# A tokenizer's padded image: staged through a stage of its own in DRAM instead of kept in SBUF

## What was changed

A new stage, `pad_image`, runs ahead of the tokenizer. It zeroes a whole padded tile in SBUF, loads the four images into its inside, stores both halves to a new DRAM tensor `xpad` and waits for the stores. The tokenizer loses its `img` tile, its border memsets and its image loads; its patch DMAs read the same windows from `xpad` in DRAM. The 21 loads of weights and biases are issued by SyncE ahead of the patches, where ScalarE issued them before.

```diff
--- before.py
+++ after.py
@@ -101,6 +101,32 @@
         return Done(self.sem(name), lead)
 
 
+def pad_image(nc, sems, A):
+
+    with ExitStack() as ctx:
+        m = Place(nc, "pad", ctx, sems)
+        img = m.sb("img", [128, 2, PW, PW])
+        zeroed, loaded, stored = m.sem("zeroed"), m.sem("loaded"), m.sem("stored")
+        block = ctx.enter_context(nc.Block())
+
+        @block.vector
+        def _(dve):
+            dve.memset(img[:], 0.0).then_inc(zeroed, 1)
+
+        @block.sync
+        def _(sp):
+            sp.wait_ge(zeroed, 1)
+            for h in range(2):
+                for s in range(2):
+                    sp.dma_start(img[C * s:C * s + C, h, 1:1 + IMG, 1:1 + IMG],
+                                 A["x"][2 * h + s]).then_inc(loaded, 16)
+            sp.wait_ge(loaded, 64)
+            for h in range(2):
+                sp.dma_start(A["xpad"][2 * h:2 * h + 2].rearrange("b c n -> (b c) n"),
+                             img[:, h, :, :].rearrange("p a b -> p (a b)")).then_inc(stored, 16)
+            sp.wait_ge(stored, 32)
+
+
 def tokenize(nc, sems, A):
 
     NT, RING, NPR = 5, 2, B // 2
@@ -110,7 +136,6 @@
         w1, w3 = m.sb("w1", [128, NT, C]), m.sb("w3", [128, NT, C])
         w2, b2 = m.sb("w2", [128, NT * 128]), m.sb("b2", [128, NT])
         b1, b3 = m.sb("b1", [128, 1]), m.sb("b3", [128, 1])
-        img = m.sb("img", [128, NPR, PW * PW])
         left, right = m.sb("left", [128, B, 10 * PW]), m.sb("right", [128, B, 10 * PW])
 
         h1 = m.sb("h1", [128, 2, CH])
@@ -119,8 +144,7 @@
         psH = [m.bank(f"psH{i}") for i in range(2)]
         psS = [ctx.enter_context(nc.psum_tensor(f"tok_psS{i}", [128, 2, 512], F32)) for i in range(RING)]
         psO = [m.bank(f"psO{i}") for i in range(2)]
-        w_in, zeros, border = m.sem("w_in"), m.sem("zeros"), m.sem("border")
-        img_in = [m.sem(f"img_in{t}") for t in range(NPR)]
+        w_in, zeros = m.sem("w_in"), m.sem("zeros")
         patches_in = [m.sem(f"patches_in{t}") for t in range(NPR)]
         h0_out = [m.sem(f"h0_out{t}") for t in range(NPR)]
         hidden_mm, hidden, h0_done = m.done("hidden_mm"), m.done("hidden"), m.done("h0_done")
@@ -141,21 +165,25 @@
 
         @block.sync
         def _(sp):
-            sp.wait_ge(border, 4)
-            for t in range(NPR):
-                for s in range(2):
-                    sp.dma_start(img[C * s:C * s + C, t, :].rearrange("c (r w) -> c r w", w=PW)[:, 1:1 + IMG, 1:1 + IMG],
-                                 A["x"][2 * t + s]).then_inc(img_in[t], 16)
+            for k in range(NT):
+                r = slice(128 * k, 128 * k + rows[k])
+                sp.dma_start(w1[0:rows[k], k, :], A["tok_W1"][r, :]).then_inc(w_in, 16)
+                sp.dma_start(w3[0:rows[k], k, :], A["tok_W3"][r, 0:C]).then_inc(w_in, 16)
+                sp.dma_start(b2[0:rows[k], k:k + 1], A["tok_b2"][r, :]).then_inc(w_in, 16)
+            for s in range(2):
+                half = slice(C * s, C * s + C)
+                sp.dma_start(w2[half, :], A["tok_W2"][0:C, :]).then_inc(w_in, 16)
+                sp.dma_start(b1[half, :], A["tok_b1"]).then_inc(w_in, 16)
+                sp.dma_start(b3[half, :], A["tok_b3"]).then_inc(w_in, 16)
             with sp.Fori(0, NJ) as j:
                 for t in range(NPR):
                     prods.wait_free(sp, j * STEPS + (t * NT + NT - 1))
-                    sp.wait_ge(img_in[t], 32)
                     base = j * (ROWS * PW)
-                    for s in range(2):
+                    for b in (2 * t, 2 * t + 1):
                         for tile, lo, off, ln in ((left, 0, 0, 580), (left, 64, 1, 579),
                                                   (right, 0, 2, 578), (right, 64, PW + 2, 520)):
-                            sp.dma_start(tile[lo:lo + 64, 2 * t + s, 0:ln],
-                                         img[C * s:C * s + C, t, bass.ds(base + off, ln)]).then_inc(patches_in[t], 16)
+                            sp.dma_start(tile[lo:lo + 64, b, 0:ln],
+                                         A["xpad"][b][:, bass.ds(base + off, ln)]).then_inc(patches_in[t], 16)
 
         @block.tensor
         def _(pe):
@@ -203,16 +231,6 @@
             for d in (hidden, gates, h0_done):
                 d.start(act)
             act.preload_act_table_set("sigmoid_and_others")
-            for s in range(2):
-                half = slice(C * s, C * s + C)
-                act.dma_start(b1[half, :], A["tok_b1"]).then_inc(w_in, 16)
-                act.dma_start(w2[half, :], A["tok_W2"][0:C, :]).then_inc(w_in, 16)
-                act.dma_start(b3[half, :], A["tok_b3"]).then_inc(w_in, 16)
-            for k in range(NT):
-                r = slice(128 * k, 128 * k + rows[k])
-                act.dma_start(w1[0:rows[k], k, :], A["tok_W1"][r, :]).then_inc(w_in, 16)
-                act.dma_start(w3[0:rows[k], k, :], A["tok_W3"][r, 0:C]).then_inc(w_in, 16)
-                act.dma_start(b2[0:rows[k], k:k + 1], A["tok_b2"][r, :]).then_inc(w_in, 16)
             act.wait_ge(w_in, NW)
 
             def relu(j, t):
@@ -243,10 +261,6 @@
         @block.vector
         def _(dve):
             prods.start(dve)
-            edges = img[:].rearrange("p t (r w) -> p t r w", w=PW)
-            for row in (0, PW - 1):
-                dve.memset(edges[:, :, row, :], 0.0).then_inc(border, 1)
-                dve.memset(edges[:, :, 1:PW - 1, row], 0.0).then_inc(border, 1)
             dve.memset(w3[64:128, NT - 1, :], 0.0).then_inc(zeros, 1)
             dve.memset(gated[64:128, NT - 1, :, :], 0.0).then_inc(zeros, 1)
             with dve.Fori(0, NJ) as j:
@@ -2330,6 +2344,7 @@
         nc.clear_and_free_semaphores(sems)
         nc.all_engine_barrier()
 
+    run(pad_image)
     run(tokenize)
     run(layer_norm, "ln1", "h0", "hn", ("norm1_g", "norm1_b"), 2)
     run(scan_inputs)
@@ -2379,7 +2394,7 @@
     return out
 
 
-SCRATCH = {"h0": (C, T), "hn": (C, B * (L + 4)), "mamba": (E, 5, T), "yz": (E, T), "vals": (B * HEADS, 128, NKT * (HD + 1)),
+SCRATCH = {"xpad": (B, C, PW * PW), "h0": (C, T), "hn": (C, B * (L + 4)), "mamba": (E, 5, T), "yz": (E, T), "vals": (B * HEADS, 128, NKT * (HD + 1)),
            "att": (B * HEADS, HD + 1, L), "w": (1, T)}
```

## The program it belongs to

```python
def _L0_tok_ref(x, W1, b1, W2, b2, W3, b3):
    t = _unfold3x3(x)                      # zero padding 1: [B, 56*56, 64*9]
    h1 = jax.nn.relu(jnp.einsum('bld,dc->blc', t, W1) + b1)
    s = jax.nn.sigmoid(jnp.einsum('blc,cd->bld', h1, W2) + b2)
    out = jnp.einsum('bld,dc->blc', t * s, W3) + b3
    return out
```

## Where the time went without the edit

| | before |
|---|---|
| median of 3 runs | 5100.59 us (5095.54 to 5106.55) |
| the profiled execution | 5106.55 us, span 5104.9 us |
| PE, DVE, ACT, POOL busy, share of the span | 80%, 76%, 61%, 48% |
| DMA | 257.56 MB, mean 50 GB/s |
| first matmul of the tokenizer | 33.41 us |
| first issue of the next stage | 243.26 us |
| mean granted TensorE clock | 0.847 of full speed |

### One profiled run, no edit

One profiled execution on the slowest core, in us unless ns is written; L12 is line 12 of the kernel. 1 busy time (PEld: TensorE's weight loads), 2 busy tenths in 40 slices (PEclk: granted clock), 3 DMA queues, 4 the chain that ended last, 5 costly groups with the idle time before them and its releaser, 6 DMA issues. The chain is left out here.

```text
span 5104.9 us, 85604 instructions
## 1 busy us (share of the span) xinstructions
PE 4102.0 (80%) x23932; PEld 1227.0 (24%) x23932; DVE 3863.5 (76%) x4445; ACT 3091.1 (61%) x6227; POOL 2457.4 (48%) x1993
## 2 busy tenths in 40 slices
PE   6866677777777766996389999999999999999878
PEld 2233111111111112443122222222222222222223
DVE  2368799999999951664588888888888888888425
ACT  3367455555555546213167877777777777778744
POOL 0022799999999950000034444444444444444411
PEclk9988566666666678997589999999999999999978
DMA  6356211111101130002411111111111111111011
GB/s 113 77 172 233 64 44 43 30 44 44 43 29 44 43 82 10 0 1 55 115 39 31 39 43 43 38 30 41 43 42 32 37 43 43 40 30 39 14 32 30
DMA packets 159297, 257.56 MB, mean 50 GB/s; under 512 B 56560, under 2 KB 126174, under 8 KB 158622
## 3 DMA queue, kind: packets, MB, share of 16 engines
q1 hardware_dynamic: 129098, 184.81, 13.3%
q0 software_dynamic: 24960, 66.32, 4.3%
q10 hardware_dynamic: 4820, 1.22, 0.2%
HBM read 157.20 MB, written 78.00 MB: 46 GB/s over the span
## 5 line engine op out<-in xcount | busy, mean ns | idle before, releaser
L1858 DVE TENSOR_REDUCE sb_att_pm<-att_ps_m 128x2 f32<-128x784 f32 (+10 forms) x1920 | 1874.3, 1026 | 389.1 <-PE att_ps_m L1817 331.0
L1840 ACT ACTIVATE sb_att_prob<-att_ps_s 128x448 f32<-128x448 f32 (+5 forms) x3744 | 1699.8, 535 | 596.2 <-PE att_ps_s L1788 515.0
L1788 PE MATMUL att_ps_s<-sb_att_qb,sb_att_kb 64*128 64x448 bf16 (+5 forms) x3744 | 927.8, 355 | 137.5 <-ACT sb_att_prob L1840 57.8
L1803 PE MATMUL att_ps_o<-sb_att_prob,sb_att_vh 128*32 128x448 f32 (+5 forms) x7488 | 1003.0, 541 | 0.0
L900 DVE TENSOR_TENSOR_SCAN sb_scan_h<-scan_ps_dt,sb_scan_last,sb_scan_drive 128x448 f32<-128x448 f32 x896 | 963.7, 1131 | 0.6 <-ACT scan_ps_dt L864 0.6
L932 POOL TENSOR_TENSOR sb_scan_ch<-sb_scan_h,sb_scan_mid 128x896 f32<-128x896 f32 x448 | 921.0, 2080 | 0.4
L864 ACT ACTIVATE scan_ps_dt<-scan_ps_dt,sb_scan_a_neg 128x448 f32<-128x448 f32 x896 | 506.9, 604 | 568.3 <-PE scan_ps_dt L838 568.1
L1883 POOL TENSOR_TENSOR sb_att_low<-sb_att_o,sb_att_one 64x448 f32<-64x448 f32 x224 | 208.5, 931 | 1154.3 <-ACT sb_att_o L1847 1154.3
L1817 PE MATMUL att_ps_m<-sb_att_kb,sb_att_qb 64*128 64x392 bf16 (+10 forms) x3840 | 621.7, 353 | 151.4 <-DVE sb_att_pm L1858 78.6
L838 PE MATMUL scan_ps_dt<-sb_scan_dtq,sb_scan_sel 96*128 96x448 bf16 x896 | 355.6, 493 | 224.5 <-DVE sb_scan_h L900 223.7
L1788 PEld LDWEIGHTS att_ps_s<-sb_att_qb,sb_att_kb 64*128 64x128 bf16 x3744 | 276.0, 93 | 984.6 <-ACT sb_att_prob L1840 875.0
(11 more groups left out here) (279 smaller groups left out, 4024.3 us busy)
## 6 DMA issues: line engine op xcount, KB each, us to landing
sb_att_qb<-mid_q_rows SPq DMA_DIRECT2D x768, 49.0 KB
sb_scan_mid<-mid_mamba SPq DMA_DIRECT2D x28, 896.0 KB
mid_mamba<-sb_inp_res POOLq DMA_DIRECT2D x28, 672.0 KB, 6.2
mid_dt_parts<-sb_inp_parts POOLq DMA_DIRECT2D x28, 672.0 KB, 6.8
sb_att_kb<-mid_k_rows SPq DMA_DIRECT2D x128, 147.0 KB
sb_att_kb<-mid_k_rows SPq DMA_DIRECT2D x128, 98.0 KB
sb_scan_dtq<-mid_dt_parts SPq DMA_DIRECT2D x84, 112.0 KB
sb_scan_duq<-mid_dt_parts SPq DMA_DIRECT2D x84, 112.0 KB
```

The source lines that it names most:

```text
L1788: mult = pe.matmul(ps_s[s][:, live:CH], kb2[rows, p, k0:k0 + KT], qb2[rows, p, q0 + live:q0 + CH], start=True, stop=lo >= hi)
L1803: mult = pe.matmul(ps_o[32 * k:32 * k + 32, live:CH], vh[:, h, VW * kt:VW * kt + 32], prob[:, s, k, live:CH], start=kt < 4, stop=kt >= n_t ...
L1840: act.activation(prob[:, s, kt % 4, live:CH], ps_s[slot(p, tile, NT, NS)[0]][:, live:CH], ACT.Exp).then_inc(exps.sem, 1)
L1858: dve.tensor_reduce(pm[:, h, t, 2 * k:2 * k + 2], ps_m[s][:, :, 0:w], AX_X, ALU.max).then_inc(max_read.sem, 1)
```

## Expected

The prediction took the tokenizer's loop as matmul-bound; serial work ahead of it moves the first matmul from 33.4 to 68 us, +34.6 us less at most 3 of loop waits, giving 5135 us, range 5120 to 5152.

## Timing with the edit

New time over old: 1.0052, so slower.

| | before | after |
|---|---|---|
| median | 5100.29 us (4 runs) | 5130.59 us (4 runs, 5122.85 to 5144.60) |
| ratio after / before | | 1.0052, 95% interval 1.0034 to 1.0069 |
| span of the profiled execution | 5104.9 us | 5123.0 us |
| first matmul of the tokenizer | 33.41 us | 62.28 us |
| last matmul group of the tokenizer starts | 234.70 us | 262.70 us |

The change made the kernel slower by 0.52%, about 26 us by the ratio and 30 us by these medians. In all, ten executions of the kernel after were timed, and the four of this median lie high among them: the ten are between 5121.35 and 5144.60 us, with a median of 5124.9 and a mean of 5127.0, and it is this mean that stands 0.52% above that of the kernel before. All of the delay is there by the first matmul. The timeline of the kernel after shows the chain (start us, length us, engine, line, operation); its rows answer to the earlier trace rows.

What follows compares the result with a forecast made beforehand.

Steps and rivals of the forecast that it cites:

- The loop is bound by the matmuls, so a cheaper patch copy gives back 3 us at most: Tokenizer loop: the five TensorE waits for patches after the first total only 3.2 us, the most a cheaper copy returns.
- The counter-scenario: Tokenizer loop: SBUF-to-SBUF copies are the limit, DRAM patches save 5 us per iteration; 5100 us; chance within 0.2% 0.05.
- The whole-tile memset costs 6.1 us and ends near 7.2: Head of the padding stage: 6,728 elements a partition, scaled from a 896-element memset of 0.81 us, take 6.1 us.
- The images have landed 20.2 us after their first issue: Padding stage after the memset: four image loads take 17.70 us to issue plus 2.5 to land, ending at 27.4.
- Store and boundary cost 21 us: End of the padding stage: 17 us for storing 3.44 MB, 2 to land, 2 for the boundary, ending at 48.4.
- Weight loads on SyncE's queue cost 12 us: Tokenizer start: 21 weight loads, formerly hidden on the other queue, stand ahead of the patches for 12 us, until 60.4.

## Review

### Why the prediction held, and which of its terms were off

The prediction said: slower, 5135 us, in a range of 5120 to 5152, because the change puts serial work ahead of the first matmul and can't win anything behind it. The kernel measured 5130.6 us against 5100.3, ratio 1.0052 (1.0034 to 1.0069); the median of all ten executions of it is 5124.9, ten below the forecast. The direction and the mechanism were right. That the figure came so near is in part luck, as two terms of the sum were off in opposite directions.

**The main cause** is that the tokenizer's first matmul comes 28.9 us later, at 62.28 us instead of 33.41, as the images now make a whole round trip through a stage of their own before any other work may start. In the kernel before, the patches of the first two images were issued at 19.84 us, while the other two images were still arriving, and the weights had come beside the images on ScalarE's queue (its last packet at 17.0 us); now all four images are loaded, all are stored, the stage ends, then the weights are issued, then the patches. The change and three more kernels, each timed several times, show that the start of the tokenizer carries the time:

| what was changed | first matmul, us | time against the kernel before |
|---|---|---|
| kernel before, weight loads moved to SyncE's queue only | 42.36 (+8.9) | 1.0020 (1.0009 to 1.0030) |
| the change | 62.28 (+28.9) | 1.0052 (1.0034 to 1.0069) |
| kernel before with the padding stage ahead, unread | 76.72 (+43.3) | 1.0080 (1.0063 to 1.0097) |
| the change without its image loads | 37.43 (+4.0) | 1.0002 (0.9989 to 1.0014) |

The last row leaves every other part of the change in place, and its slowdown can't be told from zero.

The 28.9 us add up from the two timelines. The memset now ends, and the loads start, 6.3 us later (8.04 against 1.75). From the first image load to the first issue behind it that needs the images there are 24.8 us and another 10.4 for store and boundary, against 18.1 before (1.75 to 19.84): +17.0. The weight loads stand in the chain: +11.6. The first patches come faster, 7.5 us from first issue to matmul against 13.6: -6.0. The sum is 28.9. What made the first patches slow in the kernel before can be read from two of its rows. Its first pair of patch issues ran beside image loads, a later one did not, both out of SBUF:

```profile
19.84 5.58 SPq L157 DMA_DIRECT2D sb_tok_left<-sb_tok_img  x2
...
82.85 1.13 SPq L157 DMA_DIRECT2D sb_tok_left<-sb_tok_img  x2
```

Behind the change the first pair took 1.15 us, out of DRAM and with no image loads beside it: the image loads beside them, and not the source, slowed these issues.

Point by point:

- *The loop is bound by the matmuls, so a cheaper patch copy gives back 3 us at most.* Right. The tokenizer took 200.4 us from first to last matmul group with patches out of DRAM, 201.3 before, and 200.1 out of SBUF with the padding stage ahead unread. Over all traced kernels it was 198.1 to 200.4 us out of DRAM and 200.1 to 201.3 out of SBUF. The counter-scenario, 5 us saved in each of seven iterations, did not occur at all.
- *The whole-tile memset costs 6.1 us and ends near 7.2.* It took 5.67 us and ended at 8.02, as it started only at 2.35 us. With only the border zeroed, the first matmul came 6.6 us earlier.
- *The images have landed 20.2 us after their first issue.* Too short: 24.8 us. The issues ended after 15.5 us, and SyncE then waited 9.3 us more for the last landing, so the length of the issues plus 2.5 us is no measure of it. 3.2 MB at the 142 GB/s of the stretch from 16 to 24 us would be 22.6.
- *Store and boundary cost 21 us.* The worst term: 10.4 us. The rate was taken from SBUF copies that shared the engines with other transfers (243 GB/s) and from the image load; the store alone moved 374 GB/s. This term was 10.6 us too long and the image loads 4.6 too short; what the two left over, with less than 1 us from each other term, made the sum 5.7 us too long (68 us predicted for the first matmul, 62.28 measured).
- *Weight loads on SyncE's queue cost 12 us.* 11.6 in the timeline. But that isn't what moving them back gives: with them on ScalarE's queue behind the boundary, the first matmul came at 59.8 us, only 2.5 earlier, since it then waited for the last bias load. In the kernel before, the same move cost 8.9 us.

The Trainium skill, in DMA: Bandwidth & Descriptors, Specifications, names 512 B as the smallest transfer that runs at line rate. The trace agrees in kind: rows of 224 B moved 142 GB/s at a DMA share of 1.40, rows of 13,456 B moved 374 GB/s at 0.89. The first is a load and the second a store, and no run here changed the row length alone.

### What to carry to other kernels

Ask of a preparation stage what can run beside it: a barrier behind it ends that. The weight loads, hidden under the image loads before, and the round trip of the images together became a chain 29 us longer here. If the consuming loop waits for its input only 4 us in 200, as here, no better source for that input can pay for more than that. Cost each transfer by a rate measured on one of its kind, with the same row length and the same company (142 and 374 GB/s in one stage here), and don't read a landing time from the length of the issues.

### What the runs showed of the hardware

The last stage executes the same 344 matmuls in every kernel, but it took 119.9, 124.3, 129.2 or 134.0 us, with 14, 24, 34 or 44 us at the granted clock of 0.50 (1.2 GHz) in its middle. From 14 to 44 us at the low clock the stage grew by 14.1 us, so 10 us of low clock cost 4.7. The change had 119.9 and without its image loads 119.9 too, but 124.3 with only the border zeroed and 134.0 with the weight loads back on ScalarE's queue. The kernel before had 129.2, with the stage added 129.2, with the moved weight loads 120.4. These are single executions; the length goes neither with the change nor with how late the stage starts. What decides it was not tried. It is large enough to hide a third of the effect that was measured here, and the stages between the tokenizer and the last one, 4731.8 to 4742.2 us in these traces, vary as much, so a single execution should be compared stage by stage. The Trainium skill, in TensorE: Matmul & The Clock Gate, What's actually happening, calls the number of matmuls that run at the low clock from a kernel's start on "run-variable" for one and the same kernel. No run here shows that, as each kernel was profiled once; the figures above are of a stretch in the middle of a stage, and differ between kernels whose last stage is the same.
